# Attention and expert feed-forward layer on eight cores: two accumulators for the down projections, two buffers for the attention weights

**Profile.** How to read it: one execution, slowest core, us unless ns; L and a number is a source line. 1 busy time by engine, 2 the same in 40 slices (tenths; PEclk the granted TensorE clock), 3 DMA queues, 4 the chain that set the end, 5 groups by cost and what they waited for, 6 DMA issues and landing times.

```text
span 2372.9 us, 22890 instructions; the slowest of 8 cores (2354.5 to 2372.9 us)
## 1 busy us (share of the span) xinstructions
PE 1566.1 (66%) x8492; PEld 783.4 (33%) x8492; DVE 542.2 (23%) x814; ACT 564.0 (24%) x836; POOL 117.5 (5%) x136
## 2 busy tenths in 40 slices
PE   0693344457596988989707913454665788989795
PEld 0342232323342433434204412223333334434342
DVE  0253221103211121222213352111031121212212
ACT  0353122224220202112204522222242202112021
POOL 0120000000100000000001100000011000000000
PEclk9996555557598999999957955555576999999997
DMA  9222212120532543420292132212108233424212
GB/s 225 40 37 58 57 35 66 47 42 1 90 53 40 87 60 62 71 36 1 40 223 29 34 59 57 66 34 67 21 1 128 50 53 54 72 36 71 36 30 77
DMA packets 142341, 139.37 MB, mean 59 GB/s; under 512 B 73239, under 2 KB 106136, under 8 KB 142234
## 3 DMA queue, kind: packets, MB, share of 16 engines
q0 software_dynamic: 60960, 84.55, 23.0%
q1 hardware_dynamic: 76890, 36.60, 6.1%
q10 hardware_dynamic: 4384, 16.78, 2.1%
HBM read 189.36 MB, written 33.10 MB: 94 GB/s over the span
## 4 chain that ended last, share of the span: by engine, by line
PE 59%; DMA 17%; DVE 9%; issue 7%; ACT 5%; another core or an unknown queue 2%; SPq 0%; DVEq 0%; ACTq 0%; POOL 0%; POOLq 0%
PE ps_A L335 31%; PE ps_B L335 19%; PE ps_t L341 9%; DVE xtm L363 3%; DMA swide<-awdram 3%; DMA scdram<-swide 3%; DVE bscr L363 3%; DMA wpool<-Su 2%; ACT R L354 2%; DMA qpark<-Wd 2%; DMA wpool<-Wd 2%; DMA bscr<-x 1%; DMA wpool<-Sd 1%; DMA wrf<-Wr 1%
## 5 line engine op out<-in xcount | busy, mean ns | idle before, releaser
L335 PE MATMUL ps_A<-wpool,R 128*128 128x512 bf16 x1792 | 418.6, 388 | 28.4 <-DMA wpool<-Su 17.9
L335 PE MATMUL ps_B<-wpool,R 128*128 128x512 bf16 (+1 forms) x1472 | 338.4, 375 | 76.4 <-DVE xtm L363 25.7
L354 ACT COPY R<-ps_t 128x512 bf16<-128x512 bf16 (+2 forms) x242 | 186.6, 785 | 782.3 <-PE ps_t L341 779.4
L341 PE MATMUL ps_t<-sb_ident,bscr 128*128 128x128 bf16 x1312 | 147.3, 265 | 338.1 <-DVE bscr L363 207.7
L350 ACT ACTIVATE fscr<-ps_A 128x512 f32<-128x512 f32 x236 | 140.8, 599 | 494.3 <-PE ps_A L335 483.4
L335 PEld LDWEIGHTS ps_A<-wpool,R 128*128 128x128 bf16 x1792 | 173.6, 99 | 230.5 <-issue 47.2
L341 PEld LDWEIGHTS ps_t<-sb_ident,bscr 128*128 128x128 bf16 x1312 | 113.0, 119 | 391.0 <-issue 358.5
L335 PEld LDWEIGHTS ps_B<-wpool,R 128*128 128x128 bf16 x1472 | 136.6, 100 | 269.5 <-issue 132.1
L341 PE MATMUL ps_t<-sb_ident,swide 128*128 128x128 bf16 (+1 forms) x512 | 111.0, 281 | 133.0 <-DMA swide<-awdram 130.5
L335 PE MATMUL ps_B<-qpark,R 128*128 128x512 bf16 x512 | 130.1, 400 | 39.7 <-DVE xtm L363 26.3
L363 DVE SCALAR_TENSOR_TENSOR xtm<-ps_B,xtm 128x512 f32<-128x512 f32 x128 | 82.4, 685 | 289.4 <-PE ps_B L335 289.4
(11 more groups left out here) (130 smaller groups left out, 1179.5 us busy)
## 6 DMA issues: line engine op xcount, KB each, us to landing
scdram<-swide SPq DMA_DIRECT2D x16, 648.0 KB, 3.1
swide<-awdram SPq DMA_DIRECT2D x16, 576.0 KB, 4.5
xtm<-x ACTq DMA_DIRECT2D x2, 4096.0 KB, 30.2
wpool<-Wkv POOLq DMA_DIRECT2D x4, 2048.0 KB, 35.2
qpark<-Wg POOLq DMA_DIRECT2D x8, 1024.0 KB, 28.6
kpark<-Wu POOLq DMA_DIRECT2D x8, 1024.0 KB, 33.5
wpool<-Wg POOLq DMA_DIRECT2D x8, 1024.0 KB, 16.4
wpool<-Wu POOLq DMA_DIRECT2D x8, 1024.0 KB, 21.4
```

Of the source, the lines that this page charges most:

```text
L335: e.matmul(d, l, r, start=s0, stop=s1),
L341: P.op("tensor", lambda e, d=dst, s=src: e.transpose(d, s, ident[:]), rd=[src, ident[:]], wr=[dst], tag=tag, strips=strips)
L354: P.op("scalar", lambda e, o=out, i=in_: e.copy(o, i), rd=[in_], wr=[out], tag=tag)
```

**Timings so far.**

| | before |
|---|---|
| time, median of 3 (lowest to highest) | 2383.73 us (2380.18 to 2386.4) |
| profiled execution: its time, and span of its slowest core | 2374.53 us, 2372.9 us |
| TensorE matmul busy | 1566.1 us (66%) |
| VectorE, ScalarE busy | 542.2 us (23%), 564.0 us (24%) |
| chain of waits, by engine | PE 59%, DMA 17%, DVE 9%, issue 7%, ACT 5% |
| TensorE idle until VectorE's addition to xtm (line 363) | 52.0 us in 110 waits |
| TensorE idle until the load of awdram | 130.5 us in 14 waits |
| one addition to xtm on VectorE (128x512, two for each tile and group) | 685 ns |
| granted TensorE clock, attention stage of the first half (200 to 545 us) | 0.50 of full speed |

**Reference program.**

```python
# attention: q, k, v = silu projections, q and k normalised per head
scores = stack([einsum('blhd,blhd->blh', q, k_pad[:, w:w+L]) for w in range(17)]) * SCALE
attn = softmax(scores - (1 - soft_mask) * 10000)
out = sum(attn[..., w] * v_pad[:, w:w+L] for w in range(17))
x = layernorm(x + silu(out @ Wout))
# feed-forward
logits = x @ Wr + expert_bias            # top 2 of 8 experts, softmax -> rw
h = silu(x @ Wg[e]) * (x @ Wu[e])        # each expert e
y = sum_e rw[:, e] * (h @ Wd[e])  +  (silu(x @ Sg) * (x @ Su)) @ Sd
x = layernorm(x + y)
```

**Change tried.** Down projections: token tile i accumulates in ps_B[:, 0:1024] when i is even and in ps_A[:, 0:1024] when it is odd, and the addition to xtm (with the squares in the last group) is issued one tile later, after the matmuls of the next tile. Attention weights: awdram of tile i is loaded into a part of R1 (even) or of kpark (odd), neither in use otherwise at that time, instead of into swide.

```diff
--- before.py
+++ after.py
@@ -310,6 +310,7 @@
 
         P = Prog()
         awide = swide[:].bitcast(BF16)[:, 0:WIDE]
+        awideP = None
 
         import os as _os
         _LIM = float(_os.environ.get("KPHASE", "inf"))
@@ -610,16 +611,19 @@
                     abfc[i % 2][:].rearrange("p (h w) -> p h w", h=NH),
                     tag=f"asc{hx}")
 
+            awideP = [R1[:, 6144:6144 + WIDE], kpark[:, 0:WIDE]]
+
             def emit_B(i):
-                dma("sync", awide, aw_dram[i], tag=f"awrb{hx}")
+                aw = awideP[i % 2]
+                dma("sync", aw, aw_dram[i], tag=f"awrb{hx}")
                 ao_tm = R1[:, 4096 + 1024 * (i % 2):4096 + 1024 * (i % 2) + 1024]
                 for w in range(2):
                     for hh in range(8):
                         s = 8 * w + hh
                         tr(ps_t0[:, 128 * hh:128 * hh + 128],
-                           awide[:, 144 * s:144 * s + 128], tag=f"aT{hx}")
+                           aw[:, 144 * s:144 * s + 128], tag=f"aT{hx}")
                         tr(ps_t1[0:16, 128 * hh:128 * hh + 128],
-                           awide[:, 144 * s + 128:144 * s + 144], tag=f"aTb{hx}")
+                           aw[:, 144 * s + 128:144 * s + 144], tag=f"aTb{hx}")
                     scopy(ATa[w], ps_t0[:], tag=f"aTe{hx}")
                     scopy(ATb[w], ps_t1[0:16, :], tag=f"aTbe{hx}")
                     av = (ps_A[:, 0:512], ps_A[:, 512:1024])[w]
@@ -965,8 +969,9 @@
                             tag=f"Wd{e_}{hx}")
 
                 last_grp = gi_ == len(groups) - 1
-                for i in range(NT):
-                    eo = ps_B[:, 0:1024]
+
+                def eo_mms(i):
+                    eo = (ps_B[:, 0:1024], ps_A[:, 0:1024])[i % 2]
                     first = True
                     for k_, e_ in enumerate(grp):
                         nch = (E if grp[0] == "sh" else FEXP) // 128
@@ -984,6 +989,9 @@
                                    (k_ == ng - 1) and c == nch - 1,
                                    tag=f"eo{hx}")
                         first = False
+
+                def eo_tail(i):
+                    eo = (ps_B[:, 0:1024], ps_A[:, 0:1024])[i % 2]
                     for gi2 in range(2):
                         xsl = xtm[:, 1024 * i + 512 * gi2:1024 * i + 512 * gi2 + 512]
                         acc_ap = (u1st[:, 4 * NT + i:4 * NT + i + 1] if
@@ -996,6 +1004,12 @@
                     if last_grp:
                         act(qfm[0][:], xtm[:, 1024 * i:1024 * (i + 1)], AF.Square,
                             accum=u1st[:, NT + i:NT + i + 1], tag=f"u2sq{hx}")
+
+                for i in range(NT):
+                    eo_mms(i)
+                    if i >= 1:
+                        eo_tail(i - 1)
+                eo_tail(NT - 1)
 
             ck(9)
             table(AF.Ln, AF.Exp)
```

**After the run.** Run time went down by 3.6%.

| | before | after |
|---|---|---|
| time, median | 2384.64 us (10 runs) | 2299.78 us (8 runs) |
| ratio after / before, 95% interval | | 0.9636 (0.9613 to 0.9659) |
| profiled execution: its time, and span of its slowest core | 2374.53 us, 2372.9 us | 2296.24 us, 2294.7 us |
| TensorE idle until an addition to xtm | 52.0 us and 13.2 us | 5.8 us and 0.7 us |
| TensorE idle until the load of awdram | 130.5 us | 74.6 + 53.1 = 127.7 us |

The kernel takes 3.6% less time; 0.9636 x 2384.64 is 2297.8 us, 87 us less (the interval allows 81 to 92 us).

What follows compares the result with a forecast made beforehand. The prediction took TensorE as the bound of the down projections: 2383.7 - 88 (second accumulator) + 7 (group boundaries) - 1 (attention buffers) = 2302 us, between 2288 and 2322 us, with a chance of 0.96 for faster.

Steps and rivals of the forecast that it cites:

- The bound: Down projections: TensorE bounds them, pausing after each token tile for VectorE's addition; tiles take 4.72 us, their matmuls 3.46 us.
- The sum of the stage: Down projections of both halves: 88 us gained at 70 boundaries of 1.26 us, less 7 us given back.
- What was given back: Group boundaries: next group's first gate matmul waits for the eighth tile's addition in ps_A, about 0.9 us at 8 places, 7 us.
- The second part: Attention stage: separate weight buffers let the awdram load start perhaps 0.1 us earlier at each of 14 places, 1 us.
- One step of this forecast: Attention stage: the awdram load stands behind the second score store on an in-order queue, which waits for the first to land.
- What was feared: Down projections: denser work drops the clock to 0.50, 277 us more, about 2579 us; little weight, slower overall given 0.02.
- Weights did not hold TensorE more: Down projections: the next group's weights, loaded during gate and up at DMA share 0.52, shouldn't take the gain back.

**Why the prediction was right.**

**The outcome and its cause.** 2302 us was forecast and 2299.78 us measured, a ratio of 0.9636 (0.9613 to 0.9659). The cause is the second PSUM accumulator of the down projections: with it alone, the attention weights back in their old buffer, the ratio was 0.9643 (0.9581 to 0.9705); with the attention buffers alone it was 0.9996 (0.9954 to 1.0038). A token tile of the down projections took 4.72 us with one accumulator and takes 3.46 us with two.

**The bound was read right.** The prediction took TensorE as the bound of the down projections, with a pause after each token tile until VectorE had emptied the only accumulator. A tile took 4.72 us for matmuls that need 3.46 us; after the change it takes 3.46 us, and TensorE's idle time until the addition fell from 65.2 us (52.0 and 13.2 us in the list of waits) to 6.5 us. That idle time was itself too small a measure of the cost: 70 boundaries at 1.26 us are 88 us. In a tile of the kernel before TensorE was idle 0.73 us ahead of the first matmul and 0.22 us behind it, 0.95 us together. The other 0.31 us are, as the profile draws them, the ends of its two bursts: a matmul that stands alone is given 0.38 us, while in an unbroken run one starts every 3.46 / 16 = 0.22 us. The distance from one tile's start to the next, less that of the same matmuls where nothing holds them, counts this too; the waits don't. The Trainium skill, Perfetto Trace Analysis, section Matmuls, says that independent matmul groups should rotate through different PSUM banks so that emptying one overlaps the next group's matmuls; this trace agrees, with 1.26 us at each boundary.

**The sum of the stage.** 88 - 7 = 81 us was forecast for the down projections of both halves. From the first addition of a half to its last the 8 cores took 446.4 us before and 406.7 us after (mean of both halves), 79 us less in all; with the other runs that have one accumulator or two in the same order it is about 80 us. The profiled executions differ by as much: their cores took 2363.7 and 2284.9 us in the mean, 79 us apart. The stage so accounts for all of what these two executions differ by. Why the ratio over many executions says 87 us stays open; its interval begins at 81 us.

**What was given back.** The prediction put 7 us on the eighth tile, which now stands in the bank where the next group's first gate matmul writes. The changed kernel shows 8 such waits of at most 0.73 us, 5.8 us in all, each a delay of 0.88 us. With even and odd tiles exchanged they vanish, and the stage is 2.9 us shorter in each half (mean of 8 cores), 5.8 us in all. As a time of the whole kernel this was not resolved: the ratio with the tiles exchanged was 0.9612 (0.957 to 0.9654).

**The second part was worth nothing.** 1 us was forecast for separate buffers for the attention weights. Their load started 3.62 us after the tile's first score store before and 3.61 us after. It stands on an in-order queue behind the second score store, and this one waits for the first to land, 2.96 us, because the recorded ranges of the two overlap in DRAM. With that wait taken away the load started 1.45 us after the first store with two buffers and 3.32 us with the shared one: the separate buffers do free it, but beside a second wait for the same event, the landing of the first store. The ratio shows it as well: 0.9572 (0.9544 to 0.9601) with two buffers and 0.9956 (0.9927 to 0.9985) with the shared one. The Trainium skill, DMA: Bandwidth & Descriptors, section Anatomy of one DMA — SWDGE (gpsimd) path, says that DMA engines do not wait on semaphores and that any such wait happens on the issuing sequencer before dispatch; the section is on GpSimd's path, and the trace agrees for SyncE's queue, where the load was issued only after the store ahead of it had been released (408.75 behind 408.27 us). One step of this forecast was not right: it put every load behind a score store. The last load of each half has none ahead of it, and with its own buffer it started 5.6 us after the load ahead of it instead of 19.0 us (5.5 instead of 18.5 us in the second half). That this too was worth nothing has another cause, ScalarE's copy of the tile ahead, which the prediction did not name; there it was right by luck.

**What was feared.** A denser stage could have cost the clock: 277 us if it had fallen to the 0.50 of the attention stage. In a window of the denser down projections TensorE was busy for 14.00 of 14 us at a granted clock of 1.00. Weights did not hold TensorE more than before either: it waited 50.7 us for the down projections' weights before and 50.3 us after.

**What turned out not to matter.** The diff also moves the addition one tile later in the program. With the two accumulators and the addition issued at once the ratio was 0.9625 (0.9571 to 0.9679) and a tile took the same 3.46 us.

**What to carry to other kernels.**

Price a single accumulator by the distance of its tiles less that of the same matmuls running free, not by the idle time in the list of waits; and look which later matmul writes the bank that the last tile ends in, since the order of the two accumulators decides whether a boundary waits. Before separating a buffer, follow every wait of the transfer that it should free, and the transfers ahead of it on its queue: two waits that end together hide each other. Dependencies recorded by the span of a strided access can join accesses that touch no common byte.

**What the runs showed of the hardware that was not expected.**

Starting the load of awdram while both score stores were in flight lengthened it. On the slowest core the 12 loads inside the loop took 4.94 to 6.18 us, against 4.24 to 4.62 us in the changed kernel; over the 8 cores the median is 5.6 against 4.5 us (of the 48 such loads in each whose landing the trace tells), and the second store took 3.7 us instead of 2.9 us. So of the 2.2 us of earlier start about 1.3 us a tile were kept. A single load says little: in the run with the accumulators exchanged, where the load starts as late as before, some took up to 6.9 us.
